# The identity matrix of a fused attention and feed-forward kernel: made by GpSimd instead of loaded

**Profile.** How to read it: one execution, slowest core, us unless ns; L and a number is a source line. 1 busy time by engine, 2 the same in 40 slices (tenths; PEclk the granted TensorE clock), 3 DMA queues, 4 the chain that set the end, 5 groups by cost and what they waited for, 6 DMA issues and landing times.

```text
span 79.0 us, 1490 instructions; the slowest of 8 cores (77.4 to 79.0 us)
## 1 busy us (share of the span) xinstructions
PE 73.0 (92%) x544; PEld 56.3 (71%) x544; DVE 60.6 (77%) x114; ACT 45.5 (58%) x70; POOL 42.9 (54%) x40
## 2 busy tenths in 40 slices
PE   4999949999999999999999999999999999999910
PEld 4997224566878786888786878777787688788900
DVE  3654578799975992899995969997999782798660
ACT  6101259917289389759789976997339592333000
POOL 7940200023496917599994057360796492867830
PEclk9999999999999999999999999999999999999996
DMA  1848999992099979739003190824520000000455
GB/s 10 230 59 313 303 282 323 308 363 108 0 282 336 311 229 340 235 60 209 8 4 127 32 234 11 137 93 172 92 41 0 8 0 0 0 0 0 157 193 182
DMA packets 13158, 11.44 MB, mean 145 GB/s; under 512 B 8928, under 2 KB 9312, under 8 KB 12896
## 3 DMA queue, kind: packets, MB, share of 16 engines
q1 hardware_dynamic: 12000, 7.69, 34.2%
q10 hardware_dynamic: 1152, 3.67, 15.4%
HBM read 9.26 MB, written 2.10 MB: 144 GB/s over the span
## 4 chain that ended last, share of the span: by engine, by line
PE 64%; DMA 10%; POOL 10%; issue 4%; ACT 3%; SPq 3%; DVE 2%; ACTq 0%
PE b L675 25%; PE b L679 12%; DMA stage_q<-in_wq 10%; PE b L698 7%; PE o_ps L778 5%; PE b L797 5%; PE b L793 5%; PE t_ps L734 3%; POOL stage_q L398 3%; PE s_ps L763 2%; ACT k_diag L263 2%; POOL qT L377 2%; POOL kT L377 2%; POOL stage_q L403 2%; SPq L155 1%
## 5 line engine op out<-in xcount | busy, mean ns | idle before, releaser
L263 ACT ACTIVATE k_diag<-kT 32x512 f32<-32x512 f32 x16 | 10.1, 629 | 3.0 <-POOL kT L377 2.9
L263 ACT ACTIVATE p_diag<-probT 32x512 f32<-32x512 f32 x16 | 10.1, 628 | 2.9 <-DVE probT L571 2.8
L377 POOL TENSOR_TENSOR kT<-k_raw,small 128x512 f32<-128x512 f32 x4 | 6.3, 1583 | 7.8 <-DVE k_raw L524 7.8
L363 POOL TENSOR_TENSOR stat<-stat,minus_half 128x1 f32<-128x1 f32 x4 | 3.5, 874 | 11.9 <-DVE stat L470 11.9
L420 POOL TENSOR_TENSOR x_res<-x_in,fb_row 128x512 f32<-128x512 f32 x4 | 5.1, 1285 | 6.8 <-DVE x_in L576 6.8
L675 PE MATMUL b<-wo_hi,oT 128*128 128x512 f32 x32 | 8.4, 404 | 0.0
L675 PE MATMUL b<-wv_hi,xT 128*128 128x512 f32 x32 | 8.1, 395 | 0.0
L377 POOL TENSOR_TENSOR qT<-q_raw,small 128x512 f32<-128x512 f32 x4 | 6.3, 1587 | 2.8 <-DVE q_raw L518 2.8
L692 PE MATMUL b<-two_over_e 128*128 128x128 f32 x30 | 6.1, 387 | 1.1 <-DVE two_over_e L588 1.1
L675 PEld LDWEIGHTS b<-wv_hi,xT 128*128 128x128 f32 x32 | 6.0, 187 | 1.5
L675 PEld LDWEIGHTS b<-wo_hi,oT 128*128 128x128 f32 x32 | 5.8, 188 | 1.6 <-issue 0.4
(11 more groups left out here) (81 smaller groups left out, 165.8 us busy)
## 6 DMA issues: line engine op xcount, KB each, us to landing
x_in<-in_x SPq DMA_DIRECT2D x4, 256.0 KB, 6.9
stage_k<-in_wk SPq DMA_DIRECT2D x4, 256.0 KB, 6.9
stage_q<-in_wq SPq DMA_DIRECT2D x4, 256.0 KB, 7.9
stage_v<-in_wv SPq DMA_DIRECT2D x2, 512.0 KB, 9.9
stage_q<-in_wf ACTq DMA_DIRECT2D x1, 1024.0 KB, 6.3
stage_k<-in_wo ACTq DMA_DIRECT2D x1, 1024.0 KB, 10.8
x_res<-in_res ACTq DMA_DIRECT2D x4, 256.0 KB, 5.7
v_mem<-v_b SPq DMA_DIRECT2D x4, 256.0 KB, 2.3
```

What stands on the lines that cost most here:

```text
L263: last = act.activation(dst[t % 2][quad, r * E:(r + 1) * E], src[quad, :], ACT.Copy)
L377: return pool.tensor_tensor(dst[:].rearrange("p (n h) -> p n h", h=H), src[:].rearrange("p (h n) -> p n h", h=H), small[:, at].unsqueeze(1 ...
```

**Starting point.**

- time, median of 3 runs: 81.86 us (81.08 to 81.89)
- the profiled execution's own time: 81.22 us
- its span, slowest of 8 cores (77.4 to 79.0 us): 79.0 us
- TensorE products busy: 73.0 us, 92%
- VectorE busy: 60.6 us, 77%
- ScalarE busy: 45.5 us, 58%
- GpSimd busy: 42.9 us, 54%
- granted TensorE clock, slowest core: 0.992
- identity transfer: issue at 1.2 us, issue to landing: 2.9 us

**Reference program.**

```python
def reference(x, Wq, bq, Wk, bk, Wv, bv, Wo, bo, weight, bias):
    x = x + attention(layernorm(x))
    x = x + ffn(layernorm(x))
    return x

def attention(x):                         # x: 4 x 1024 x 512, H = 16 heads of D = 32
    q = rope((x @ Wq.T + bq).reshape(B, S, H, D))
    k = rope((x @ Wk.T + bk).reshape(B, S, H, D))
    v = (x @ Wv.T + bv).reshape(B, S, H, D)
    qk = einsum('bshd,bstd->bsht', q, k) / sqrt(D)      # heads against heads of one token
    att = softmax(qk, axis=-1)
    out = einsum('bsht,bstd->bshd', att, v)
    out = swapaxes(out, 1, 2).reshape(B, S, E)
    return out @ Wo.T + bo

def ffn(x):
    bw = where(weight >= 0, 1, -1) * mean(abs(weight), per output row)
    return einsum('bsi,oi->bso', x, bw) + bias
```

**Change tried.** GpSimd fills the tile `eye` with ones and keeps the diagonal with one affine select; the input that held the identity and its transfer are gone. The two instructions stand behind the memset of `minus_half` and ahead of the two clears of `k_diag`. The first transposes wait for the select instead of the transfer.

```diff
-        eye_ld, small_ld, bv_ld, bo_ld, fb_ld = (sem(n) for n in ("eye_ld", "small_ld", "bv_ld", "bo_ld", "fb_ld"))
+        eye_ones, eye_made, small_ld, bv_ld, bo_ld, fb_ld = (sem(n) for n in ("eye_ones", "eye_made", "small_ld", "bv_ld", "bo_ld", "fb_ld"))
...
             load_x(0)
-            sp.dma_start(eye[:], ident).then_inc(eye_ld, 16)
             weight("k", wk, 0)
             load_x(1)
             weight("k", wk, 1)
...
+            def identity():
+                pool.memset(eye[:], 1.0).then_inc(eye_ones, 1)
+                pool.wait_ge(eye_ones, 1)
+                pool.affine_select(eye[:], eye[:], pattern=[[1, P]], compare_op=ALU.is_equal, fill=0.0, base=0,
+                                   channel_multiplier=-1).then_inc(eye_made, 1)
+
             pool.memset(minus_half[:], -0.5).then_inc(half_done, 1)
+            identity()
             zeros(pool, k_diag[1], k_zeroed[1])
             zeros(pool, k_diag[0], k_zeroed[0])
             rstd1(0, shift=False)
...
                 if t == 0:
-                    pe.wait_ge(eye_ld, 16)
+                    pe.wait_ge(eye_made, 1)
```

More of the change, by code:

```diff
@@ L30, with build @@
 CONSTS = 2 * H + 2
-def build(nc, x, res, wq, wk, wv, wo, wf, bv, bo, fb, ident, consts, out, v_mem):
+def build(nc, x, res, wq, wk, wv, wo, wf, bv, bo, fb, consts, out, v_mem):
     with ExitStack() as ctx:
@@ L912 @@
         "wo": weight(g["L0_attn_Wo"], 1), "wf": weight(g["L0_ffn_weight"], 1),
-        "bv": g["L0_attn_bv"], "bo": g["L0_attn_bo"], "fb": g["L0_ffn_bias"], "ident": np.eye(P, dtype=np.float32), "consts": consts,
+        "bv": g["L0_attn_bv"], "bo": g["L0_attn_bo"], "fb": g["L0_ffn_bias"], "consts": consts,
     }
```

**Predicted.** The prediction took the landing of the first query weights, for which TensorE waits, to bound the kernel. Its sum was 81.86 - 0.4 (earlier weights) + 0 (hidden GpSimd work) = 81.46, about 81.5 us, range 80.9 to 82.2 us.

**After the run.** Faster: a run takes 0.67% less time than it did.

The changed kernel took 81.42 us against 82.03 us for the kernel before (medians of 22 runs each, on the same chips in turn); the ratio is 0.9933, 95% interval 0.9904 to 0.9962. That is 0.67% faster, or 0.55 us of 82.03 us (0.31 to 0.79 us by the interval). A core's clock differs from execution to execution, so the two profiled executions, 81.22 us before and 81.47 us after, do not by themselves show the gain.

What follows compares the result with a forecast made beforehand.

Steps and rivals of the forecast that it cites:

- That the weights land earlier, by 0.4 us: Early in the kernel: without the identity transfer the first query weights land 0.2 to 0.5 us earlier, taken as 0.4 us.
- the issue slot of 0.48 us on SyncE: SyncE queue at the start: one issue fewer, so every later weight and token transfer is asked for 0.48 us earlier.
- the 0.21 us reckoned from the rate: Early transfers, where limited by rate: only 64 KB goes, 0.21 us at the 308 GB/s of 8 to 11 us.
- The premise that these weights set the end: TensorE early on: it waited 1.03 us for the first query weights, so their landing is what moves the end.
- That GpSimd's 0.5 us would be hidden: GpSimd before its power step: the two added instructions cost 0.5 us, hidden by its 0.76 us wait for statistics.
- 81.86 - 0.4 + 0: Whole kernel: 81.86 us less 0.4 us for earlier weights, plus 0 for GpSimd's added work, gives 81.46 us.
- The strongest way to the other side: GpSimd's select takes 2 us or more, first transposes come 1.5 us late, time near 82.5 us; slower by over 1%: 0.09.

**Why the prediction was right in its time and wrong in its sum.**

**The main cause of the measured outcome** is outside the span. GpSimd's program became longer by the identity's instructions, and the last 8 KB transfer of instructions then came 5.9 us before the last instruction of the kernel instead of 1.0 us after it. The time less the longest span fell from 2.23 to 1.75 us: 0.48 us of the 0.61 us gained on the chip where both kernels ran side by side. A memset and a select on a spare tile at the end of GpSimd's list, in the kernel before with its transfer left in, gave the same, 1.71 us outside the span, and were 0.44 us faster on the whole. One GpSimd memset moved the transfer 0.4 us sooner and took 0.4 us off. Two memsets at the end of VectorE's list moved nothing. That the length of GpSimd's program moves both the transfer and the time outside is shown. That the closing stretch waits for the transfer is argued, since the profile has no rows there: with one memset the time outside had already fallen to 1.8 us while the transfer still began 0.6 us after the end, and with two it began 2.0 us ahead of the end and the time outside was the same.

The Trainium skill, page Runtime: NRT & Kernel Launch, section Instruction fetch mechanics, says that an engine's sequencer fetches the next block of instructions while it executes the present one, and that the cost of crossing a block boundary is mostly hidden. The runs agree in so far as a last transfer 2.0 to 6.0 us ahead of the span's end went with the shorter 1.7 to 1.8 us outside; one that began 1.0 us after the end went with 0.4 to 0.5 us more.

**That the weights land earlier, by 0.4 us: right in size, the reason in doubt.** With the 64 KB transfer put back into the changed kernel, the span grew by 0.41 us (plus-minus 0.31). The prediction counted mostly on the issue slot of 0.48 us on SyncE. With the slot kept and only 8 KB moved, the kernel took 82.45 us, the time of the changed kernel (82.48 us), and with the slot freed by giving the transfer to ScalarE it took 83.42 us, no better than the 83.09 us of the kernel before, though there the first token tile landed 0.7 to 0.8 us later and took a gain away. So the runs point to the bytes rather than the slot, without ruling the slot out: the kernel with 8 KB moved also had executions of 83.5 us and more outside that mean, one of them with its query weights at 8.5 to 11.5 us. Whether the bytes cost the 0.21 us reckoned from the rate or twice that, the interval leaves open.

The premise that these weights set the end holds for one core at a time. In the profiled execution before, seven of the eight cores began the first query products without a wait for their weights, and the eighth, the slowest, waited 1.03 us. The changed kernel, run again on another chip, had a core that waited 0.94 us, and it was again the slowest.

**That GpSimd's 0.5 us would be hidden: mis-sized.** The two instructions took 0.49 us as estimated, and GpSimd still waited 0.48 us before its power on the profiled core. But the prediction read one core, and on the other seven there was no wait for query weights that could swallow a late power. In the profiled execution before, the power began between 4.63 and 5.29 us on the eight cores; with the clears now ending at 4.89 us, two cores of the execution after began it at 4.87 us with no wait. Beside equal transfers, the kernel with the identity made on the chip had a span 0.28 us (plus-minus 0.25) longer. The first instruction also came 0.07 us later in its span, at 0.31 us instead of 0.24 us, in every program with a select. So this term may have been about 0.3 us instead of 0, on an interval that only just leaves out zero. That the early GpSimd work is its cause is not shown: two memsets at the end of GpSimd's list, with the early work left alone, went with a span 0.74 us (plus-minus 0.36) longer.

**The step that failed** is the sum "81.86 - 0.4 + 0". It had no term for what lies outside the span, 0.48 us, and put the early GpSimd work at 0, where the spans differ by 0.28 us. Measured on one chip, the sum is -0.41 + 0.28 - 0.48 = -0.61 us; its three terms are differences between the same three kernels, so they must add up. The two missed terms leave -0.20 us. The kernel before took 82.03 us beside the changed one, and the sum had started 0.17 us lower, at 81.86 us. These two nearly cancel, and so the forecast of 81.5 us stood beside 81.42 us: that closeness is luck. The strongest way to the other side, a select of 2 us or more, did not come: it took 0.29 us.

The granted clock was a rival, since the slowest core of the profiled execution after ran at 0.964 against 0.992 before. On the chip where both ran side by side the mean of all cores was 0.957 after and 0.958 before, so it is not the cause.

**What to carry to other kernels.**

Subtract the longest span from the time of every run before you explain a difference from the rows inside the span: here that remainder agreed within 0.15 us among the runs of one kernel, and it held four fifths of the gain. When a change adds or takes instructions, look where the last instruction transfer falls, and test the gain with instructions that do nothing, on the same engine and on another. A slack read on one of eight cores is the slack of that core; read all eight, and go by the smallest.

**What the runs showed of the hardware that was not expected.**

- The last 8 KB of instructions can be fetched after the kernel's last instruction. Where that was 1.0 us after it, the time outside the span was 2.2 to 2.3 us; a single memset more on GpSimd brought the transfer to 0.6 us after it and the time outside to 1.8 us.
- With a 64 KB transfer issued by a second engine at the start, beside the first 256 KB token tile, that tile landed 3.3 to 4.0 us after its issue on the eight cores instead of 2.6 to 3.2 us.
- The slowest core of eight of the ten profiled executions was one that had waited 0.90 to 1.86 us for its first query weights, and which core it was changed from one to the next.
- In the kernel before with two GpSimd memsets at its very end, the span was 0.74 us longer (plus-minus 0.36), though the first of them starts only at 76.0 us. This stays open.
